# Shared expert moved to the front of each batch, its down product made of fp32r parts

**Profiler page.** One profiled execution on the slowest core, in us unless ns is written; L12 is line 12 of the kernel. 1 busy time (PEld: TensorE's weight loads), 2 busy tenths in 40 slices (PEclk: granted clock), 3 DMA queues, 4 the chain that ended last, 5 costly groups with the idle time before them and its releaser, 6 DMA issues.

```text
span 604.2 us, 8176 instructions
## 1 busy us (share of the span) xinstructions
PE 579.4 (96%) x2414; PEld 390.6 (65%) x2414; DVE 380.8 (63%) x927; ACT 298.3 (49%) x608; POOL 217.6 (36%) x278
## 2 busy tenths in 40 slices
PE   6789999999999999999999999999999999999996
PEld 5656676577665675667756667657766567566762
DVE  4956665774857748656666666577485775765542
ACT  3673373824647344643637337382464734464331
POOL 2424513363044431633324450336204443162320
PEclk9998999999999999999999999999999999999999
DMA  7444315434145322654235331543415532155210
GB/s 275 181 170 140 123 71 182 130 115 157 36 186 191 132 76 69 202 170 142 73 113 172 142 123 70 184 138 109 156 39 188 190 115 84 58 199 192 105 72 17
DMA packets 35116, 79.81 MB, mean 132 GB/s; under 512 B 3264, under 2 KB 17792, under 8 KB 34816
## 3 DMA queue, kind: packets, MB, share of 16 engines
q1 hardware_dynamic: 34416, 79.05, 37.6%
q10 hardware_dynamic: 656, 0.24, 0.2%
HBM read 76.13 MB, written 3.15 MB: 131 GB/s over the span
## 4 chain that ended last, share of the span: by engine, by line
PE 87%; ACT 4%; issue 4%; DVE 3%; DMA 2%; POOL 0%; POOLq 0%; SPq 0%; PEldq 0%; DVEq 0%
PE bank L1159 35%; PE bank L995 12%; PE bank L997 11%; PE bank L996 11%; PE bank L1101 5%; PE bank L1085 2%; PE bank L1105 2%; PE bank L1110 2%; ACT L673 2%; PE bank L1055 1%; PE bank L1069 1%; PE bank L1064 1%; PE bank L1056 1%; PE bank L1077 1%; DVE prod L938 1%
## 5 line engine op out<-in xcount | busy, mean ns | idle before, releaser
L1159 PE MATMUL bank<-prod,dn 128*128 128x512 f32 x528 | 258.3, 595 | 0.0
L938 DVE TENSOR_TENSOR prod<-bank,cwb 128x512 f32<-128x512 f32 x256 | 170.8, 682 | 100.7 <-ACT bank L673 79.9
L673 ACT ACTIVATE bank<-bank 128x512 f32<-128x512 f32 x256 | 142.0, 581 | 67.2 <-PE bank L997 66.7
L995 PE MATMUL bank<-xl,up_hi 128*128 128x512 f32 (+1 forms) x264 | 146.2, 554 | 9.8 <-DVE prod L938 9.8
L1159 PEld LDWEIGHTS bank<-prod,dn 128*128 128x128 f32 x528 | 98.0, 189 | 56.2 <-issue 41.3
L997 PE MATMUL bank<-xh,up_hi 128*128 128x512 f32 (+1 forms) x264 | 104.5, 396 | 0.0
L996 PE MATMUL bank<-xh,up_lo 128*128 128x512 f32 (+1 forms) x264 | 103.9, 394 | 0.0
L497 POOL TENSOR_TENSOR mix<-decay,smask 128x512 f32<-128x512 f32 x32 | 41.7, 1304 | 143.6 <-DVE smask L875 143.6
L485 POOL TENSOR_TENSOR spread_hi<-upper,da_hi 128x512 fp32r<-128x512 f32 x32 | 39.7, 1241 | 120.2 <-DVE da_lo L794 102.5
L995 PEld LDWEIGHTS bank<-xl,up_hi 128*128 128x128 f32 (+1 forms) x264 | 49.7, 188 | 44.2 <-issue 21.4
L996 PEld LDWEIGHTS bank<-xh,up_lo 128*128 128x128 f32 (+1 forms) x264 | 49.8, 189 | 22.5 <-issue 19.4
(11 more groups left out here) (129 smaller groups left out, 717.2 us busy)
## 6 DMA issues: line engine op xcount, KB each, us to landing
cwb<-cw_rows SPq DMA_DIRECT2D x128, 512.0 KB, 4.4
x_tok<-x SPq DMA_DIRECT2D x8, 256.0 KB, 2.8
dn<-w_down SPq DMA_DIRECT2D x2, 1024.0 KB, 12.2
x_res<-x SPq DMA_DIRECT2D x8, 256.0 KB, 2.8
out<-S SPq DMA_DIRECT2D x8, 256.0 KB, 4.5
landing<-w_up SPq DMA_DIRECT2D x3, 512.0 KB, 9.1
cw_rows<-cws SPq DMA_DIRECT2D x16, 64.0 KB, 2.1
prod<-w_up SPq DMA_DIRECT2D x1, 512.0 KB, 7.3
```

What stands on the lines that cost most here:

```text
L673: act.activation(hid[:, :], hid[:, :], ACT.Silu).then_inc(u_read.sem, 1)
L938: dve.tensor_tensor(prod[:, p % DEPTH, :], bank[U_BANK[p % len(U_BANK)]][:, :], cwb[:, i % BLOCKS, p % 2, :], ALU.mult)\
L995: pe.matmul(out_, lhs_hi, rhs_lo, start=start, stop=False)
L1159: pe.matmul(bank[Y_BANK][:, :], dn[0:n, p, :], prod[0:n, p % DEPTH, :], start=(p == 0), stop=(p == NP)).then_inc(down_done.sem, 1)
```

**Timings so far.**

| What | Value |
|---|---|
| median of 3 runs | 607.22 us |
| profiled execution, its own time | 605.93 us |
| its span in the profile | 604.2 us |
| mean granted TensorE clock, share of full | 0.996 |
| TensorE matmul busy | 579.4 us (96%), 2414 instructions |
| VectorE busy | 380.8 us (63%), 927 instructions |
| ScalarE busy | 298.3 us (49%), 608 instructions |
| GpSimd busy | 217.6 us (36%), 278 instructions |
| chain that ended last | TensorE 87%, ScalarE 4%, issue 4%, VectorE 3% |

**Computes.**

```python
shared = jax.nn.silu(xf @ Ws_up) @ Ws_down            # Ws_up [128, 64], Ws_down [64, 128]
...
h = jax.nn.silu(jnp.einsum('td,edf->etf', xf, W_up))
y = jnp.einsum('etf,efd->etd', h, W_down)
routed = jnp.einsum('etd,te->td', y, cw)
return (shared + routed).reshape(B, S, D)
...
xn = _layernorm(x, axis=-1)
s = _L0_attn_ref(xn, ...)
g = _silu(_L0_ffn_ref(xn, ...))
x = x + s * g
```

**Change tried.** The shared expert becomes step 0 of a batch, and the pairs steps 1 to 32. Its up weights are loaded twice side by side, so that both halves of the 128 rows hold the same hidden values. After silu in place, ScalarE copies all 128 rows to `shared` in fp32r; VectorE overwrites the second half with silu minus the copy. The down weights are loaded twice one above the other and split into high and low parts; TensorE runs two fp32r matmuls in place of one in fp32. Steps take their up banks in turn across batches, the counters of weighted products have 33 per batch, the down products 4 to 6 lie one step later, and in the first batch the up product of step 3 is issued before the scan's `between` products.

```diff
-        DOWN_SLOT = [2, 3, 4, 4, 5, 6, 8, 9, ...
+        DOWN_SLOT = [2, 3, 4, 4, 6, 7, 7, 9, ...
-        prod_ready = signal("weighted_hidden_ready", NP)
+        prod_ready = signal("weighted_hidden_ready", NQ)
+        def u_bank(b, p):
+            return bank[U_BANK[(b + p) % len(U_BANK)]]
...
             def activate(b, p):
                 u_filled.wait(act, b, p)
-                if p < NP:
-                    hid = bank[U_BANK[p % len(U_BANK)]]
-                    act.activation(hid[:, :], hid[:, :], ACT.Silu).then_inc(u_read.sem, 1)
-                else:
-                    after_use(act, b, p)
-                    act.activation(prod[0:F, p % DEPTH, :], bank[U_BANK[p % len(U_BANK)]][0:F, :], ACT.Silu).then_inc(u_read.sem, 1)
+                hid = u_bank(b, p)
+                act.activation(hid[:, :], hid[:, :], ACT.Silu).then_inc(u_read.sem, 1)
+                if p == 0:
+                    u_read.wait(act, b, 0)
+                    down_done.wait_previous(act, b, 0)
+                    act.activation(shared[:, :], hid[:, :], ACT.Copy).then_inc(shared_high_ready.sem, 1)
...
             def weigh(b, p):
+                if p == 0:
+                    shared_high_ready.wait(dve, b)
+                    dve.tensor_tensor(shared[F:2 * F, :], u_bank(b, 0)[F:2 * F, :], shared[F:2 * F, :].bitcast(F32),
+                                      ALU.subtract).then_inc(prod_ready.sem, 1)
+                    return
...
             into = Mixer(merge(scan(0), enter(1), splits_left()))
+            into.advance(UP_LOWS_LATER[0])
+            dve.wait_ge(s_shared_hi, 1)
+            dve.tensor_tensor(ws_lo[:, :], ws_land[:, :], ws_hi[:, :].bitcast(F32), ALU.subtract).then_inc(s_shared_lo, 1)
+            weigh(0, 0)
             into.advance(WHEN["taps"][2])
-            weigh(0, 0)
             experts(0, into)
...
             def up(b, p):
-                if p >= len(U_BANK):
-                    prod_ready.wait(pe, b, p - len(U_BANK))
-                elif p:
+                after(prod_ready, pe, b, p - len(U_BANK)) if p >= len(U_BANK) else \
                     prod_ready.wait_previous(pe, b, p - len(U_BANK) + NQ)
-                else:
-                    u_read.wait_previous(pe, b)
...
             def down(b, p):
-                (prod_ready if p < NP else u_read).wait(pe, b, p)
-                n = P if p < NP else F
-                pe.matmul(bank[Y_BANK][:, :], dn[0:n, p, :], prod[0:n, p % DEPTH, :],
-                          start=(p == 0), stop=(p == NP)).then_inc(down_done.sem, 1)
+                prod_ready.wait(pe, b, p)
+                if p == 0:
+                    if b == 0:
+                        pe.wait_ge(s_shared_lo, 1)
+                    pe.matmul(bank[Y_BANK][:, :], ws_lo[:, :], shared[:, :], start=True, stop=False)
+                    pe.matmul(bank[Y_BANK][:, :], ws_hi[:, :], shared[:, :], start=False, stop=False).then_inc(down_done.sem, 1)
+                    return
+                k = p - 1
+                pe.matmul(bank[Y_BANK][:, :], dn[:, k, :], prod[:, p % DEPTH, :], start=False, stop=(p == NP))\
+                    .then_inc(down_done.sem, 1)
...
             pe.wait_ge(w_out_landed, 16)
+            into.advance(SLOT["cum"][0])
+            up(0, U_LEAD)
             into.advance(SLOT["between"][0])
```

More of the change, by code:

```diff
@@ L69, in build @@
     N = (w_proj.shape[1] - 2 * DI - H - E) // 3
-    F = ws_up.shape[1]
+    F = ws_up.shape[1] // 2
     NP = E // 2
@@ L91, in build @@
         up_hi, up_lo = sb("up_hi", [P, NP + 1, P], F32R), sb("up_lo", [P, NP + 1, P], F32R)
-        dn = sb("dn", [P, NP + 1, D])
+        dn = sb("dn", [P, NP, D])
+        ws_land = sb("ws_land", [P, D])
+        ws_hi, ws_lo = sb("ws_hi", [P, D], F32R), sb("ws_lo", [P, D], F32R)
         wp_hi, wp_lo = sb("wp_hi", [P, w_proj.shape[1]], F32R), sb("wp_lo", [P, w_proj.shape[1]], F32R)
@@ L143, in build @@
         prod = sb("prod", [P, DEPTH, T])
+        shared = sb("shared", [P, T], F32R)
         gate_t = sb("gate_t", [P, T])
@@ L175, in build @@
                 "outp": [19, 22, 24, 30], "xnt": [15], "tok": [20, 20, 20, 21], "cwt": [29]}
-        DOWN_SLOT = [2, 3, 4, 4, 5, 6, 8, 9, 11, 12, 12, 13, 15, 16, 16, 18, 19, 20, 20, 20, 24, 24, 24, 25, 26,
+        DOWN_SLOT = [2, 3, 4, 4, 6, 7, 7, 9, 11, 12, 12, 13, 15, 16, 16, 18, 19, 20, 20, 20, 24, 24, 24, 25, 26,
                      27, 30, 31, 31, 32, 33, 35, 35]
@@ L237, in build @@
         s_setup = sem("setup_made")
+        s_shared_hi, s_shared_lo = sem("shared_down_high_made"), sem("shared_down_low_made")
         s_passed = sem("lone_waits_passed")
@@ L274, in build @@
         u_filled, u_read = signal("up_in_psum", NQ), signal("hidden_ready", NQ)
-        prod_ready = signal("weighted_hidden_ready", NP)
+        prod_ready = signal("weighted_hidden_ready", NQ)
+        shared_high_ready = signal("shared_high_part_ready", 1)
         down_done = signal("down_product_done", NQ)
@@ L360, in build @@
         land_proj = mix[:, :, :, :].rearrange("p a h t -> p (a h t)")[:, 0:WP]
-        land_su = gate_t[:, 0:F]
+        land_su = gate_t[:, 0:2 * F]
+        def u_bank(b, p):
+            return bank[U_BANK[(b + p) % len(U_BANK)]]
         def up_quarter(q):
@@ L406, in spread_weights @@
                     if i >= BLOCKS:
-                        prod_ready.wait(sp, b, 2 * (i - BLOCKS) + 1)
+                        prod_ready.wait(sp, b, 2 * (i - BLOCKS) + 2)
                     else:
-                        prod_ready.wait_previous(sp, b, 2 * (i - BLOCKS) + 1 + NP)
+                        prod_ready.wait_previous(sp, b, 2 * (i - BLOCKS) + 2 + NP)
                     kept = cw_rows[bass.ds(b % 2, 1), :, :].rearrange("a (h q) t -> (a h) q t", h=2)
@@ L558, in _ @@
                       grown_ready, decay_ready, affexp_ready, cw_kept, ss_ready, ygt_ready,
-                      u_read, gate_ready):
+                      u_read, shared_high_ready, gate_ready):
                 s.start(act)
@@ L564, in _ @@
             act.dma_start(land_su, ws_up).then_inc(ws_up_landed, 16)
-            act.dma_start(dn[0:F, NP, :], ws_down).then_inc(ws_down_landed, 16)
+            act.dma_start(ws_land[:, :], ws_down).then_inc(ws_down_landed, 16)
             act.wait_ge(w_proj_landed, 16)
@@ L697, in _ @@
             act.wait_ge(ws_up_landed, 16)
-            act.activation(up_hi[:, NP, 0:F], land_su, ACT.Copy).then_inc(s_split_hi, 1)
+            act.activation(up_hi[:, NP, :], land_su, ACT.Copy).then_inc(s_split_hi, 1)
             act.wait_ge(s_const, CONSTANTS)
@@ L718, in _ @@
             split_high(1, SPLITS[1][0], SPLITS[1][1])
+            act.wait_ge(ws_down_landed, 16)
+            act.activation(ws_hi[:, :], ws_land[:, :], ACT.Copy).then_inc(s_shared_hi, 1)
             activate(0, 0)
@@ L931, in weigh @@
             def weigh(b, p):
+                if p == 0:
[3 more added lines that the diff above has]
+                    return
                 u_read.wait(dve, b, p)
-                i = p // 2
-                if p % 2 == 0:
+                k = p - 1
+                i = k // 2
+                if k % 2 == 0:
                     dve.wait_ge(cwb_landed[i % BLOCKS], b * (NP // 2 // BLOCKS * 16) + 16 * (i // BLOCKS + 1))
                 after_use(dve, b, p)
-                dve.tensor_tensor(prod[:, p % DEPTH, :], bank[U_BANK[p % len(U_BANK)]][:, :], cwb[:, i % BLOCKS, p % 2, :],
-                                  ALU.mult)\
+                dve.tensor_tensor(prod[:, p % DEPTH, :], u_bank(b, p)[:, :], cwb[:, i % BLOCKS, k % 2, :], ALU.mult)\
                     .then_inc(prod_ready.sem, 1)
@@ L949, in experts @@
             def experts(b, mixer):
-                for p in range(NP):
+                for p in range(NQ):
                     if p:
@@ L962, in _ @@
             for n, (whole, hi, lo) in enumerate(((land_proj, wp_hi[:, :], wp_lo[:, :]),
-                                                 (land_su, up_hi[:, NP, 0:F], up_lo[:, NP, 0:F]))):
+                                                 (land_su, up_hi[:, NP, :], up_lo[:, NP, :]))):
                 dve.wait_ge(s_split_hi, n + 1)
@@ L1138, in up @@
                     btd_ready.wait(pe, b, p)
-                n = P if p < NP else F
[L1140 to L1145, removed]
+                k = p - 1 if p else NP
+                if b == 0 and p == 0:
+                    pe.wait_ge(s_split_lo, 2)
+                elif b == 0 and k % QUARTER == 0:
+                    pe.wait_ge(s_split_lo, 2 + k // QUARTER + 1)
+                mm3(u_bank(b, p)[:, :], up_hi[:, k, :], up_lo[:, k, :], at(xh, b), at(xl, b)).then_inc(u_filled.sem, 1)
             def down(b, p):
@@ L1152, in down @@
                         cw_kept.wait(pe, b)
[L1153 to L1156, removed]
-                (prod_ready if p < NP else u_read).wait(pe, b, p)
-                n = P if p < NP else F
-                pe.matmul(bank[Y_BANK][:, :], dn[0:n, p, :], prod[0:n, p % DEPTH, :],
```

(20 more changed lines are left out.)

**Outcome.** Faster: a run takes 1.7% less time than it did.

The changed kernel takes 596.67 us (median of 4 runs, 595.7 to 597.43) against 607.28 us before (605.88 to 607.37): 10.6 us less, a ratio of 0.983 with a 95% interval of 0.9806 to 0.9853. Predicted were 603.0 us, at least 599.5: right in sign, much too small in size.

The account below looks back on a forecast made before the run. The prediction took TensorE, busy for 96% of the span, as the bound. Its terms summed as 607.2 − 3.1 − 0.7 − 1.0 + 0.6 = 603.0 us, 8 times in 10 between 599.5 and 606.5.

Parts of the forecast that it names:

- way to 610 us: Strongest opposite case: copy, subtraction and shifted down products delay silu and weighting, stalling 0.7 us per batch; slower had 0.09.
- TensorE bounds the kernel, so the sum is one of TensorE time: Whole kernel: TensorE is busy 96% of the span; between batches weighting, silu and row transfers have slack beside it.
- Most of the 9.8 us of waits for weighting lies inside batches and stays: TensorE's 9.8 us of waits for weighted products: mostly inside batches, where silu and weighting alternate with scan work; stays.
- Two fp32r matmuls for one fp32 product save 0.39 us a batch, 3.1 us over eight: Shared expert's down product: two fp32r matmuls cost 0.46 us against 0.85 us for one fp32 product.
- The price of the product that went: Shared expert's old fp32 down product: two passes of 0.425 us each, 0.85 us per batch.
- a wait of 0.15 us for the first weighting goes, 1 us in all: Batch boundary: up product 3 waits on the first weighting behind routing rows; perhaps 0.15 us a batch saved, 1 us in all.
- 0.7 us are hidden by an up product brought ahead: First batch: step 3's up product, issued ahead of the second kind of spread parts, should hide its 0.7 us wait.
- later scan work takes 0.6 us back: First batch: VectorE's scan work starts about 1 us later and may take back some gain; the sum adds 0.6 us.
- The added copy and subtraction fall into idle time at the boundary: Batch boundary: one ScalarE copy (about 0.6 us) and one VectorE subtraction (0.7 us) per batch fit in idle time.

**Why the time fell by 10.6 us and not by 4.**

The main cause of the outcome is the part that the prediction gave nothing in its sum, and named only in its way to 610 us, as a loss: three numbers in the list of steps. Down products 4 and 5 came one step later and 6 one step earlier, and that alone took the kernel before from 605.96 to 600.56 us. Putting only them back in the changed kernel brought it to 603.23 us. The second cause is that the shared expert's down product no longer runs over 64 rows: the kernel before with the new steps and this product padded to 128 rows, still fp32 and still last, took 595.57 us, where the changed kernel on the same chip took 594.52 us. These two parts account for the change within its uncertainty, which leaves room for about 1 us of other things.

Point by point, what the prediction said:

- **TensorE bounds the kernel, so the sum is one of TensorE time.** This is where the size was lost. TensorE is busy 96% of the span, but each batch has two distances early on that other engines set. From the scan's second convolution projection to its last spread product (the one that feeds the last decay exponential) it is 9.56 to 9.59 us in every batch but the first, in the kernels before and after and in all the variants, by way of ScalarE, VectorE and GpSimd. From there to the up product that needs the next weighting it was 4.19 us before: exponential, table load of 1.28 us, silu, weighting. TensorE's work inside such a distance costs nothing as long as TensorE still waits there; work outside costs its time.
- **Most of the 9.8 us of waits for weighting lies inside batches and stays.** The step that failed most. These waits fell to 0.3 us. The wait, 1.06 us a batch and 1.99 us in the first, stood behind the last spread product. The old steps spent down product 4 in the first distance, where TensorE waited or was about to anyway, and held product 6 back until after the second. The new ones put products 4, 5 and 6 into the second. One more product, 0.86 us, is done by its end. Against that the second distance is now filled and 0.2 us longer by TensorE's own work (the second matmul of the up product behind it starts 4.74 us after the spread product in place of 4.53 us), and a wait of 0.4 to 0.8 us came up ahead of the spread product, which costs nothing more, as that distance was fixed. Net: 71.66 to 70.99 us a batch with the steps alone.
- **Two fp32r matmuls for one fp32 product save 0.39 us a batch, 3.1 us over eight.** Right as a price of TensorE's work, wrong as time saved in a steady batch. With the pair made one fp32 product again a batch took 70.61 us against 70.62 us. The product stands in the first distance, and the saving turned up as a longer wait, 0.81 us in place of 0.41 us.
- **The price of the product that went.** It was taken as 0.85 us, from passes over 128 rows. The one removed ran over 64 rows among 128-row ones and cost 0.39 us more; its weights, and those of the matmul behind it, were loaded after a pause of 0.76 us in place of 0.24 us. With this product padded to 128 rows a batch went from 70.99 to 70.59 us. So the sum had 3.1 us for the shared product, near enough to what the 64 rows gave (eight times 0.39 us), but by luck: the mechanism was another. The Trainium skill, "TensorEngine Tiling (Array Packing)", section "Key Properties", says that a change of tiling mode drains TensorE. The late loads fit such a drain, if the 64-row product counts as a change of mode, which no run here shows.
- **At each boundary a wait of 0.15 us for the first weighting goes, 1 us in all.** It was no wait. With the condition for it taken away alone, the kernel took 606.01 us against 605.96 us, and the starts stayed where they were.
- **In the first batch 0.7 us are hidden by an up product brought ahead, and later scan work takes 0.6 us back.** Neither was told apart by a run. The wait for the spread low part that was to be hidden, 0.6 us, is gone in the profile of the changed kernel, but also in that of the kernel before with the new steps and 128 rows, where no up product is brought ahead: in both, the 14 filler matmuls ahead of it ran at the lower clock and took 3.19 us in place of 1.72 us. The first distance from batch to batch is 79.7 us in the changed kernel and 80.2 us in that one, so no loss of 0.6 us is seen either.
- **The added copy and subtraction fall into idle time at the boundary.** Held: VectorE is 9.8 us and ScalarE 5 us busier, and the steady batch of the changed kernel, 70.62 us, is within 0.03 us of that of the variant without these. So the way to 610 us, by which these and the moved down products would make a new stall of 0.7 us a batch, did not come about.

What stays open is some 2 us in the first batch: its distance fell by 3.2 us where a steady one fell by 1.0 us. Part of this is the wait behind its last spread product, which was 1.99 us there and is 0.28 us. Its distance was 82.88 us before and 78.52 to 80.39 us in the kernels with the new steps, and two profiles of the changed kernel alone gave 79.71 and 78.52 us. The granted clock falls to 1.2 GHz there for some microseconds in most of the profiles, at different places: before, at 46 us, right after TensorE had stood for 2 us; after, at 26 us, near the end of a wait of 2.5 us. Two stretches of the changed kernel (us; then busy time and instructions of TensorE, its weight loads, VectorE, ScalarE and GpSimd; granted clock, DMA share, GB/s):

```profile
26.50:29.00 2.50, 2.18 (x5) 1.83 (x6) 2.40 (x4) 0.00 (x0) 2.50 (x3) 0.50 1.02 321
29.00:32.00 3.00, 3.00 (x16) 2.90 (x15) 2.93 (x4) 0.58 (x1) 3.00 (x3) 0.50 0.97 367
```

In the second of them lie 14 filler matmuls, which take 3.19 us; before, at the full clock, they took 1.72 us. With the new steps alone the granted clock was 1.00 from 20 to 60 us, and that profiled execution took 597.78 us where the other three took 600.49 to 600.92 us. No run separated the clock from the rest, so its share in the 2 us is not shown.

**What to carry to other kernels.**

Before a busy share is taken for the bound, look in the chain of waits for stretches that another engine sets, and ask of each piece of TensorE work whether it lies inside one: inside it costs nothing until it fills the wait there, outside it costs its time. Moving one product of 0.86 us into such a stretch was worth 0.67 us a batch; making another 0.39 us cheaper inside one was worth nothing that shows (70.62 against 70.61 us). A small product in a stream of full ones should be priced by its own starts, not by those of its neighbours; padding it with zero rows was the faster form here, by 0.40 us a batch.

**What the runs showed of the hardware.**

- An fp32 down product over 64 rows among 128-row matmuls cost 1.24 us in place of 0.85 us (four starts 1.91 us in place of 1.52 us), though it has half the rows.
- An fp32 product of 512 columns took 0.855 us, an fp32r matmul of the same columns 0.23 us, so the product costs 3.7 of them. The Trainium skill, "FP8 and Floating Point Precision", section "TensorE Precision Notes", gives true fp32 as four passes of the array; the trace comes near it with 3.7, and where they differ the measurement decides.
- The change back to silu cost ScalarE 1.28 us, and the next activation began 0.01 us later. The Trainium skill, "ScalarE: Activation LUTs", section "What ACT_TABLE_LOAD costs", gives 1283 ns for the load, which this agrees with, and a drain of 1380 ns with it, which the chain here does not show; the measurement decides.
